# Layer 0 of a graph network: sixteen gathered groups in seven buffers, the projection among the list stages, a bf16 clear, relation planes inside the stream

## The edit

Groups 0 to 15 of layer 0 take seven buffers in turn (three extra, four of the ring), and those sixteen groups are written out instead of four. ScalarE stages group i + 7 at group i up to i = 8, after `weighed` of group i and the landing of group i + 3; from i = 12 on it stages group i + 4 as before. Four of the seven groups of the projection, and the transposes of the fifth, go ahead of the first list stage on TensorE, three behind it; its weights are loaded by ScalarE's queue, and VectorE prepares them ahead of the lists. The clear of the sums takes bf16 operands instead of f32. The relation planes are computed inside the stream, at group 4, instead of ahead of it.

```diff
@@ -54,6 +54,8 @@
 LAG = (TILES - 1 + HALF) // HALF
 DEEP = 4
 AHEAD = 3
+DEPTH = DEEP + AHEAD
+LEAD = 16
 BLOCKS = ITERS // DEEP
 ROWS = 4
 ENDS = STEPS // 4
@@ -272,8 +274,9 @@
 
         def rows_at(r, i, b):
 
-            if r.layer == 0 and isinstance(i, int) and i < AHEAD:
-                return extra[:, b]
+            if r.layer == 0 and isinstance(i, int) and i < LEAD:
+                n = i % DEPTH
+                return extra[:, n] if n < AHEAD else ring[:, n % DEEP]
             return ring[:, b]
 
         def relhot_at(q):
@@ -460,16 +463,21 @@
                 body(i, 0, False)
                 body(i, 1, False)
 
-        def blocks(eng, body, before=None):
-
-            for b in range(DEEP):
-                body(b, b, 0, True)
-            with eng.Fori(1, BLOCKS - 1) as j:
-                with (before(j) if before else ExitStack()):
+        def blocks(eng, r, body, before=None):
+
+            lead = lead_of(r)
+            for i in range(lead * DEEP):
+                body(i, i % DEEP, i // DEEP, True)
+            with eng.Fori(lead, BLOCKS - 1) as j:
+                with (before(j, lead) if before else ExitStack()):
                     for b in range(DEEP):
                         body(j * DEEP + b, b, j, False)
             for i in range((BLOCKS - 1) * DEEP, ITERS):
                 body(i, i % DEEP, i // DEEP, False, i == ITERS - 1)
+
+        def lead_of(r):
+
+            return LEAD // DEEP if r.layer == 0 else 1
 
         def whole_table(r, eng):
 
@@ -512,7 +520,7 @@
             def broad(o, n, s):
                 sp.dma_start(o, n.rearrange("(a n) -> a n", a=1).broadcast_to([o.shape[0], D])).then_inc(s.sem, 16)
 
-            for l, (pj, _) in enumerate(gats):
+            for l, (pj, _) in tuple(enumerate(gats))[1:]:
                 sp.dma_start(wn[:, l, 0:D], a[f"L0_gnn_W{l + 1}"]).then_inc(pj.w.sem, 16)
                 for k, n in enumerate((f"L0_gnn_a_src{l + 1}", f"L0_gnn_a_dst{l + 1}")):
                     broad(att[:, l, k, :], a[n].rearrange("h c -> (h c)"), pj.w)
@@ -637,7 +645,7 @@
                             out=rows_at(r, i, b)[:, k, :], out_offset=None, in_=gat_table,
                             in_offset=bass.IndirectOffsetOnAxis(ap=idx_now[:, 2 * b + k // HALF, k % HALF:k % HALF + 1], axis=0),
                         ).then_inc(r.gathered[b].sem, 16)
-                blocks(pool, load)
+                blocks(pool, r, load)
 
             def gather_chunks(r, table):
                 if r.kind == "rel":
@@ -757,6 +765,10 @@
                     r.gathered[b].wait(act, 16 * RUN)
                     stage_run(r, DEEP + b, b)
 
+            act.dma_start(wn[:, 0, 0:D], a["L0_gnn_W1"]).then_inc(gats[0][0].w.sem, 16)
+            for o, n in ((att[:, 0, 0, :], "a_src1"), (att[:, 0, 1, :], "a_dst1")):
+                act.dma_start(o, a["L0_gnn_" + n].rearrange("(a h) c -> a (h c)", a=1).broadcast_to([D, D])).then_inc(gats[0][0].w.sem, 16)
+            act.dma_start(gat_bias[:, 0, :], every(a["L0_gnn_b1"])).then_inc(gats[0][0].w.sem, 16)
             project_inputs(*gats[0])
             first_lists(gats[0][1])
             for pj, r in gats:
@@ -787,8 +799,13 @@
                     act.activation(ex_ps, msg[:, b % 2, :, HEADS + D:2 * HEADS + D], ACT.Exp).then_inc(r.exped.sem, 1)
                     r.exped.wait(act, i + 1)
                     act.activation(now, now, ACT.Exp).then_inc(r.shares.sem, 1)
-                    staged_already = r.layer == 0 and isinstance(i, int) and i < AHEAD
-                    if not (staged_already or isinstance(i, int) and i >= ITERS - DEEP):
+                    if r.layer == 0 and isinstance(i, int) and i < LEAD - DEEP:
+                        nxt = i + DEPTH
+                        if nxt < LEAD:
+                            r.weighed.wait(act, i + 1)
+                            r.gathered[nxt % DEEP].wait(act, 16 * RUN * (nxt // DEEP))
+                            stage_run(r, nxt, nxt % DEEP)
+                    elif not (isinstance(i, int) and i >= ITERS - DEEP):
                         r.weighed.wait(act, i + 1)
                         stage_run(r, i + DEEP, b)
                     if not first:
@@ -813,9 +830,10 @@
                         r.logits_T.wait(act, i)
                     act.copy(src_part.rearrange("p (s h) -> p s h", h=HEADS), rows_at(r, i, b)[:, :, D:]).then_inc(r.src_part.sem, 1)
                 take_logits(0, 0, 0)
-                for b in range(DEEP):
-                    weigh(b, b, 0, True)
-                with act.Fori(1, BLOCKS - 1) as j:
+                lead = lead_of(r)
+                for i in range(lead * DEEP):
+                    weigh(i, i % DEEP, i // DEEP, True)
+                with act.Fori(lead, BLOCKS - 1) as j:
                     for b in range(DEEP):
                         weigh(j * DEEP + b, b, j, False)
                 for i in range((BLOCKS - 1) * DEEP, ITERS):
@@ -942,7 +960,7 @@
 
             def clear_sums():
                 for b in range(BANKS):
-                    pe.matmul(ps[:, b, :], zero[:], zero[:].unsqueeze(1).broadcast_to([1, 4, P]), start=True, stop=False, skip_group_check=True)
+                    pe.matmul(ps[:, b, :], ident_h[0:1, :], nothing[0:1, 0:1].broadcast_to([1, 512]), start=True, stop=False, skip_group_check=True)
 
             def places(i, q):
 
@@ -959,17 +977,44 @@
                     min_val=0, max_val=(SLOTS - 1) * D,
                     skip_runtime_bounds_check_because="a step's slot is its chunk's number modulo SLOTS, times D")[1]
 
+            def turn_inputs(pj, g):
+                if g >= 2:
+                    pj.xT.wait(pe, g - 1)
+                t, n = GROUPS[g]
+                for k in range(n):
+                    ins = pe.transpose(ps[0:D, 5 + g % 2, k * P:(k + 1) * P], x[:, t + k, :], ident[:])
+                ins.then_inc(pj.tr.sem, 1)
+
+            def multiply_inputs(pj, g):
+                width = D + 2 * HEADS
+                pj.xT.wait(pe, g + 1)
+                if g >= 2:
+                    pj.out.wait(pe, g - 1)
+                for k in range(GROUPS[g][1]):
+                    ins = pe.matmul(ps[:, (7, 4)[g % 2], k * width:(k + 1) * width], xT[:, g % 2, k, :],
+                                    wn[:, 0, 0:width], start=True, stop=True)
+                ins.then_inc(pj.mm.sem, 1)
+
             pe.wait_ge(ones_ready, 1)
+            inputs = gats[0][0]
+            inputs.inp.wait(pe, 1)
+            turn_inputs(inputs, 0)
+            for g in range(4):
+                turn_inputs(inputs, g + 1)
+                multiply_inputs(inputs, g)
             for t in range(TILES - 1):
                 pe.wait_ge(below_ready, t + 1)
-                ins = pe.matmul(ps[0:TILES - 1, 7, 0:EB * P], a_column[:, TILES - 1 - t:2 * TILES - 2 - t], below[:, t, :],
+                ins = pe.matmul(ps[0:TILES - 1, 2, 0:EB * P], a_column[:, TILES - 1 - t:2 * TILES - 2 - t], below[:, t, :],
                                 start=t == 0, stop=t == TILES - 2)
             ins.then_inc(ends_summed, 1)
             pe.wait_ge(passed_ready, 1)
             pe.matmul(ps[:, 3, 0:STEPS], ones[0:TILES - 1, :], tmp_s[0:TILES - 1, :], start=True, stop=True)\
               .then_inc(tiles_counted, 1)
-            project(0, gats[0][0], x, D + 2 * HEADS)
-            gats[0][0].out.wait(pe, len(GROUPS))
+            for g in range(4, len(GROUPS)):
+                if g + 1 < len(GROUPS):
+                    turn_inputs(inputs, g + 1)
+                multiply_inputs(inputs, g)
+            inputs.out.wait(pe, len(GROUPS))
             pe.wait_ge(picks_ready, 1)
             for q in (1, 0, 2, 3):
                 for b in range(EB):
@@ -1102,7 +1147,7 @@
                     turn_maxima(i)
                     if not first:
                         add(i - 1, (b - 1) % 2, 1)
-                blocks(pe, body)
+                blocks(pe, r, body)
                 add(ITERS - 1, 1, 0)
                 add(ITERS - 1, 1, 1)
 
@@ -1260,13 +1305,18 @@
             done(v.tensor_scalar(row_first, ones[:], ident[:, 0:1], None, ALU.mult))
             done(v.tensor_scalar(row_last, ones[:], ident[:, P - 1:P], None, ALU.mult))
             then(v.tensor_copy(ident_h[:], ident[:]))
-            v.tensor_scalar(a_column[:], iota[:, 0:2 * TILES - 1], float(TILES - 1), None, ALU.is_equal).then_inc(ones_ready, 1)
+            done(v.tensor_scalar(a_column[:], iota[:, 0:2 * TILES - 1], float(TILES - 1), None, ALU.is_equal))
+            wait()
+            v.sem_inc(ones_ready, 1)
 
             def attention_weights(l):
 
                 gats[l][0].w.wait(v, 64)
                 then(v.tensor_tensor(st[0:D, 0:2, :], att[:, l], wn[:, l:l + 1, 0:D].broadcast_to([D, 2, D]), ALU.mult))
                 then(v.tensor_reduce(wn[:, l, D:], st[0:D, 0:2, :].rearrange("p a (h c) -> p (a h) c", c=C), X, ALU.add))
+            attention_weights(0)
+            v.wait_ge(loaded, 48)
+            v.sem_inc(gats[0][0].inp.sem, 1)
```

(12 more changed lines are left out.)

## The program it belongs to

```python
def gat_layer(x, src, dst, W, a_src, a_dst, b):
    h = (x @ W).reshape(N, H, C)                    # the projection, 3125 x 64 by 64 x 64
    alpha_s = jnp.einsum('nhc,hc->nh', h, a_src)
    alpha_d = jnp.einsum('nhc,hc->nh', h, a_dst)
    e = jax.nn.leaky_relu(alpha_s[src] + alpha_d[dst], NEG_SLOPE)
    m = jax.ops.segment_max(e, dst, num_segments=N)
    ex = jnp.exp(e - m[dst])
    denom = jax.ops.segment_sum(ex, dst, num_segments=N)
    alpha = ex / (denom[dst] + 1e-16)
    out = jax.ops.segment_sum(h[src] * alpha[:, :, None], dst, num_segments=N)
    return out.reshape(N, H * C) + b

def _rgcn_conv(x, src, dst, edge_type, W_r, W_root, b):
    seg = dst * r + edge_type
    agg = jax.ops.segment_sum(x[src], seg, num_segments=n * r).reshape(n, r, d)
    cnt = jax.ops.segment_sum(jnp.ones(...), seg, num_segments=n * r).reshape(n, r, 1)
    mean = agg / jnp.maximum(cnt, 1.0)
    return jnp.einsum('nrd,rdk->nk', mean, W_r) + x @ W_root + b
```

## Where the time went without the edit

| what | value |
|---|---|
| median of 3 runs | 4254.1 us (4253.97 to 4257.18) |
| profiled execution, its own time | 4246.99 us |
| its span | 4245.2 us |
| busy over the span | PE 61%, DVE 50%, POOL 62%, ACT 8% |
| chain that ended last, by engine | POOL 55%, issue 19%, PE 16%, DVE 7%, DMA 2% |
| projection of layer 0 on TensorE | 28.0 to 46.2 us, seven groups |
| first and last gather of layer 0 | 55.3 and 612.5 us |

### Profiler output for the unedited kernel

How to read it: one execution, slowest core, us unless ns; L and a number is a source line. 1 busy time by engine, 2 the same in 40 slices (tenths; PEclk the granted TensorE clock), 3 DMA queues, 4 the chain that set the end, 5 groups by cost and what they waited for, 6 DMA issues and landing times.

```text
span 4245.2 us, 55468 instructions
## 1 busy us (share of the span) xinstructions
PE 2601.8 (61%) x15413; PEld 2236.8 (53%) x15414; DVE 2121.4 (50%) x4726; ACT 359.3 (8%) x994; POOL 2643.9 (62%) x2751
## 2 busy tenths in 40 slices
PE   7687675666675666649544458733334666556664
PEld 5587663666664666624444444333333666456553
DVE  7644343343443343455555566422227666397745
ACT  1000000000000000025000004300000000000000
POOL 4767764777736777720677760277774777577771
PEclk7555555555555555569555558755555777667766
DMA  1222212222202222319421216511111111011110
GB/s 54 57 58 59 56 39 59 55 56 54 61 24 70 55 55 55 72 64 385 133 53 51 53 35 272 228 26 26 26 26 29 32 30 28 25 33 31 28 26 12
DMA packets 175145, 275.21 MB, mean 65 GB/s; under 512 B 88497, under 2 KB 91017, under 8 KB 162533
## 3 DMA queue, kind: packets, MB, share of 16 engines
q1 hardware_dynamic: 86281, 177.57, 12.0%
q0 software_dynamic: 87552, 94.95, 10.8%
q10 hardware_dynamic: 1200, 1.20, 0.2%
HBM read 161.45 MB, written 110.86 MB: 64 GB/s over the span
## 4 chain that ended last, share of the span: by engine, by line
POOL 55%; issue 19%; PE 16%; DVE 7%; DMA 2%; ACT 0%; POOLq 0%; SPq 0%; DVEq 0%; ACTq 0%
POOL ring L654 31%; POOL ring L636 23%; PE ps L1220 6%; PE ps L1078 3%; PE ps L1140 2%; PE ps L926 1%; PE ps L1080 1%; PE ps L1005 1%; PE ps L916 1%; DVE onehot L1469 0%; DMA ring<-x_table,idx_now 0%; PE ps L1049 0%; DMA gat_nodes<-ends_table 0%; PE ps L976 0%; PE ps L940 0%
## 5 line engine op out<-in xcount | busy, mean ns | idle before, releaser
L636 POOL DMA_INDIRECT ring<-gat_table,idx_now x1200 | 1148.9, 957 | 466.1 <-issue 365.6
L1140 PE MATMUL ps<-ring,onehot 128*128 x3328 | 667.6, 384 | 939.8 <-DMA ring<-rel_table,idx_now 462.9
L1140 PEld LDWEIGHTS ps<-ring,onehot 128*128 128x128 f32 x3328 | 633.1, 292 | 981.1 <-issue 980.7
L654 POOL DMA_INDIRECT ring<-rel_table,idx_now x782 | 745.6, 954 | 602.5 <-ACT idx_now L846 365.1
L1078 PE MATMUL ps<-arena 128*128 128x80 f32 x2496 | 844.1, 442 | 64.5 <-issue 61.5
L654 POOL DMA_INDIRECT ring<-x_table,idx_now x694 | 660.8, 952 | 286.2 <-issue 209.0
L1078 PEld LDWEIGHTS ps<-arena 128*128 128x128 f32 x2496 | 669.0, 327 | 76.6 <-issue 76.3
L1080 PEld LDWEIGHTS ps<-pick_ends,arena 128*88 128x88 f32 x2496 | 508.0, 263 | 0.0
L1080 PE MATMUL ps<-pick_ends,arena 128*88 (+1 forms) x2496 | 461.5, 255 | 0.0
L1463 DVE TENSOR_SCALAR onehot<-iota,node_of,count 128x128 f32<-128x128 f32 x832 | 225.0, 375 | 398.2 <-PE ps L1140 390.4
L1731 DVE TENSOR_SCALAR arena<-ps,tile_code 128x512 bf16<-128x512 f32 x550 | 367.1, 737 | 0.3 <-DVE gat_nodes L1761 0.2
(11 more groups left out here) (310 smaller groups left out, 2450.0 us busy)
## 6 DMA issues: line engine op xcount, KB each, us to landing
arena<-node_rows SPq DMA_DIRECT2D x208, 256.0 KB, 3.2
rel_table<-arena SPq DMA_DIRECT2D x48, 1056.0 KB, 4.0
rel_table<-arena SPq DMA_DIRECT2D x48, 1024.0 KB, 3.9
ring<-gat_table,idx_now POOLq DMA_INDIRECT x1200, 2.4
ring<-rel_table,idx_now POOLq DMA_INDIRECT x782, 2.4
ring<-x_table,idx_now POOLq DMA_INDIRECT x694, 2.4
arena<-in_L_gnn_W SPq DMA_DIRECT2D x4, 1040.0 KB, 8.5
gat_nodes<-ends_table SPq DMA_DIRECT2D x3, 1000.0 KB, 4.7
```

The lines of the kernel that those rows point to most:

```text
L636: pool.indirect_dma_start(out=rows_at(r, i, b)[:, k, :], out_offset=None, in_=gat_table, in_offset=bass.IndirectOffsetOnAxis(ap=idx_now[:, ...
L654: pool.indirect_dma_start(out=rows[:, b * HALF + k, :], out_offset=None, in_=table, in_offset=bass.IndirectOffsetOnAxis(ap=idx_now[:, b, k ...
L1140: ins = pe.matmul(flat[:, bass.ds(to[k], D)], onehot[:, q, k, :], rows_flat[:, bass.ds(row[k], D)], start=False, stop=False, skip_group_ch ...
```

## Timing with the edit

The edit saved 0.61% of the run time.

The changed kernel takes 4229.85 us (median of five runs) against 4254.1 us (five runs): 24.25 us less. One of the five was a disturbed run of 4540.94 us; the other four, 4223.57 to 4236.42 us, have a median of 4227.88 us, 26.2 us less, and a ratio of 0.9939 with interval 0.9923 to 0.9955.

A forecast was written before the change was run, and what follows sets the result against it. The prediction took layer 0 to be bounded by GpSimd's 400 row gathers, one about every 1.25 us. Removing the pause (21.4 us) and an earlier first gather (3 us) gave 4254.1 - 24.4 = about 4229.5 us, range 4217 to 4242.

The forecast's parts named there:

- The pause goes, 21.4 us: Layer 0 on GpSimd: with seven buffers for 16 groups, the one pause between row gathers disappears, saving 21.4 us.
- The first gather starts 3 us earlier: Ahead of layer 0's gathers: picks no longer begin behind the projection (46.6 instead of 37.0 us); 3 us kept as gain.
- the 4 to 9 us of the forecast: List stage on TensorE: its matmuls end 4 to 9 us later, as four of seven projection groups go ahead.
- The sum: Whole kernel: 21.4 us for the pause plus 3 us for the first gather, 24.4 us off 4254.1 us.
- Relation planes computed later and the shorter clear of the sums: 0 us: Start of layer 0's stream: it starts earlier, but gathers set the end, so this gives only slack, 0 us.
- ScalarE's new waits: ScalarE in layer 0: waits for group i+3's landing matter only at about i = 8; group 16 staged some 15 us early.
- Little is given back later: Layers after layer 0: their code is the same, so little of the 24.4 us is given back.
- The forecast's other side: Before and in layer 0: lists and first gather 10 us later, landing waits bring an equal pause: 4264 us; slower given 0.04.

## Afterwards

### Why the prediction was right

The forecast was 4229.5 us in a range of 4217 to 4242 us; the median of five runs is 4229.85 us, 24.25 us under the 4254.1 us of before. The main cause: GpSimd's row gathers set the end of layer 0, and their one pause, 21.4 us of waiting for the fourth weighing (VectorE's use of a group's rows) to release a buffer, is gone, since sixteen groups take seven buffers in turn. With that part of the change alone, nothing else altered, the kernel took 4232.29 us against 4256.45 us for the kernel before on the same chip, though its lookups started as late as before. With the old buffers back in the changed kernel it took 4241.99 us, and the pause was back with 12.4 us. What the projection's move adds in total time (about 3 us by two medians) is within the scatter of runs.

Step by step:

- *The pause goes, 21.4 us.* Right. The longest idle time of GpSimd between two gathers of layer 0 fell from 21.4 to 0.3 us.
- *The first gather starts 3 us earlier.* The mechanism was right, the size a little low: 4.3 us (55.3 to 50.9 us). The projection used to stand in front of the picks, the matmuls that make the index lists, and held them for 9.6 us (operand ready at 37.0 us, start at 46.6 us). Four of its seven groups now stand ahead of the first list matmuls, which end 6.7 us later (29.8 instead of 23.1 us), inside the 4 to 9 us of the forecast; at the picks' operand 4.4 us of that are left, and the picks start 5.0 us earlier (41.6 us).
- *The sum.* 21.4 + 3 us gives 4229.7 us, which the forecast wrote as about 4229.5. With the measured 4.3 us it is 25.7 us, and the last gather of layer 0 gained 25.2 us (612.5 to 587.3 us). That they agree so closely is in part luck: the pause took a second idle time of 1.5 instead of 0.3 us with it, and the gathers of this profile were 1.5 us longer in all (GpSimd busy for 413.9 instead of 412.5 us from 40 to 620 us).
- *Relation planes computed later and the shorter clear of the sums: 0 us.* Right. With both put back the kernel took 4229.06 us. The clear then took 8.90 us instead of 2.31 us, the fourth weighing was 11.3 us later, and the last gather was not (586.0 against 587.3 us).
- *ScalarE's new waits, for an earlier group's rows to land before it copies the indices of a later one, come in at about group 8.* Put two groups too late: they begin at group 6, with 2.4 us, then 7.1 and 7.1 us. The forecast had set lookups and weighing to start as in the old timing; they start some 13 us earlier and so catch up with the gathers sooner. Where they started late, with planes and clear put back or with the buffers alone, the one such wait was at group 8 (4.2 and 5.4 us). This costs nothing. The waits only hold back work that is ahead, and with or without the early start the indices of group 16 are copied at 367 us, 19 us before GpSimd comes to it (15 us were forecast).
- *Little is given back later.* In medians this holds: 25.2 us are gained at the last gather of layer 0 and 24.25 us at the end. The one profiled run of the changed kernel shows otherwise (11.1 us less in span), but that of a kernel that differs only by the planes and the clear had 26.0 us less in span (4219.2 against 4245.2 us), while the medians of the two are 0.8 us apart. So the difference is most likely scatter of runs; each kernel has one profile, and no second one of the changed kernel shows it.

The forecast's other side, lists delayed by the projection in front and a new pause from the landing waits, did not come. The delay at the picks' operand was real (4.4 us) but shorter than the 9.6 us for which the picks had waited, and the three groups of the projection that remained were done before it: TensorE had been idle for 3.96 us when the picks began. And the landing waits held up no gather (longest idle time 0.3 us).

### What to carry to other kernels

When a producer with a fixed rate (here one gather per 1.25 us) sets the end, count its idle time by what released it: a pause that a missing buffer caused was worth its whole length, and a consumer that starts earlier only what it shortens of the same pause (9 of 21.4 us here, and nothing once the buffers were enough). Put work ahead of a stage only after comparing what it delays there with what it unblocks behind: here the projection in front delayed the picks' operand by 4.4 us, and the picks no longer waited 9.6 us behind it. And before explaining a few microseconds that a profile shows far from the change, look at a second profile.

### What was not expected of the hardware

TensorE's clock level in the last stage differed between profiles with the same instructions there: eight matmul passes took 1.03 us at a granted clock of 1.00 (2.4 GHz) and 1.90 us at 0.50 (1.2 GHz), from the third group of the second batchnorm projection on. Of five kernels' profiles the drop stood in two, the changed kernel's and that of the buffers alone; in the changed kernel's it cost about 5 us over that projection (from its first transpose to its last matmul 14.9 us instead of 10.0 us in the profile with planes and clear put back). It fell in the midst of work: TensorE had been busy for 8.7 of the 10 us before, with no pause over 1.06 us; in the profile with planes and clear put back, which kept the level, the longest pause over the same instructions was 0.60 us. The Trainium skill (TensorE: Matmul & The Clock Gate, Part 1, What's actually happening) says that a gate in front of the array passes half or all of the pulses by how busy it has recently been; the two levels in these rows agree. The same section says that the place where the level changes varies between runs; it says so of the rise at the start of matmul work, and these rows show a fall, late in the kernel, in two profiles of five.

One gather of layer 0 took 4.42 us instead of 0.94 us in every one of the five profiles. The changed kernel, timeline:

```profile
79.72 3.59 DVE L1399 TENSOR_TENSOR arena<-arena 128x3302 f32<-128x3302 f32 x1
...
80.92 4.42 POOL L644 DMA_INDIRECT arena<-gat_table,idx_now  x1 [0.30 <-issue]
...
83.34 1.88 DVE L1400 TENSOR_SCALAR by_segment<-arena 128x3302 bf16<-128x3302 f32 x1
```

It starts within one long VectorE instruction and ends at 85.34 us, 0.12 us after the next one has ended at 85.22 us. The Trainium skill (SBUF — State Buffer, section "SBUF: two separate sides") says that a DMA issued by GpSimd cannot have its descriptors written while VectorE holds the port pair that both share; the end just behind the second instruction fits that. That the gather already stood still during the first one, which reads two f32 operands and writes f32, is seen in the rows (it would have ended at 81.9 us at the usual 0.94 us) and not explained by them. No run here moved the VectorE work away to show it, and the cost is the same before and after the change, so it is no part of the result.
